# Reordered first loads on two queues, and a last stage with half of its rows normalised on GpSimd

**Trace summary.** How to read it: one execution, slowest core, us unless ns; L and a number is a source line. 1 busy time by engine, 2 the same in 40 slices (tenths; PEclk the granted TensorE clock), 3 DMA queues, 4 the chain that set the end, 5 groups by cost and what they waited for, 6 DMA issues and landing times. The chain is left out here.

```text
span 3316.6 us, 55744 instructions
## 1 busy us (share of the span) xinstructions
PE 2947.1 (89%) x16342; PEld 1650.9 (50%) x16343; DVE 2332.5 (70%) x4582; ACT 976.1 (29%) x2134; POOL 1949.2 (59%) x1967
## 2 busy tenths in 40 slices
PE   7999968888888888888779999999869999999991
PEld 6888842222222222222256666666536666666661
DVE  5888868888888888888669999999833222322236
ACT  5888840000000000000046666666511111111111
POOL 4656669999999999999644655556422222222220
PEclk9999989999999999999989999999979999999996
DMA  3555551221121122122033333333222222222236
GB/s 114 179 179 171 171 189 48 57 68 51 51 79 51 51 68 55 51 54 75 23 100 119 107 102 95 106 117 113 75 75 46 44 45 45 46 44 45 46 46 209
DMA packets 310643, 282.68 MB, mean 85 GB/s; under 512 B 72512, under 2 KB 292160, under 8 KB 310592
## 3 DMA queue, kind: packets, MB, share of 16 engines
q1 hardware_dynamic: 263104, 222.13, 23.1%
q0 software_dynamic: 25728, 34.75, 6.1%
q10 hardware_dynamic: 21760, 25.17, 2.3%
HBM read 153.64 MB, written 128.33 MB: 85 GB/s over the span
## 5 line engine op out<-in xcount | busy, mean ns | idle before, releaser
L896 PE MATMUL sc_state<-sc_z,nident 64*64 64x512 f32 x2040 | 548.6, 607 | 147.8 <-POOL sc_z L839 127.5
L839 POOL TENSOR_TENSOR sc_z<-sc_u,sc_coef 128x512 f32<-128x512 f32 x510 | 538.5, 1056 | 92.6 <-DVE sc_u L881 92.6
L896 PE MATMUL sc_state<-sc_x,ident 64*64 64x512 f32 x2048 | 553.0, 610 | 26.4 <-POOL sc_x L818 20.7
L1817 POOL DMA_INDIRECT x_d<-e_y,e_to x136 | 212.1, 1559 | 598.8 <-ACT e_y L1798 577.0
L818 POOL TENSOR_TENSOR sc_x<-sc_kv 128x512 f32<-128x512 f32 x512 | 540.2, 1055 | 12.1 <-DMA sc_kv<-coef_d 12.1
L896 PE MATMUL sc_o_p<-sc_r_prod,ident 64*64 64x512 f32 x2048 | 540.1, 592 | 0.0
L873 DVE TENSOR_TENSOR sc_prod<-sc_state,sc_coef 128x512 f32<-128x512 f32 x510 | 352.2, 691 | 165.2 <-PE sc_state L896 113.0
L896 PEld LDWEIGHTS sc_state<-sc_z,nident 64*64 64x64 f32 x2040 | 114.0, 131 | 583.5 <-issue 583.5
L1832 DVE COPY e_h_t<-e_ht_p 128x512 f32<-128x512 f32 x136 | 94.1, 692 | 418.4 <-PE e_ht_p L1763 418.4
L964 ACT COPY sc_o<-sc_o_p 128x256 f32<-128x256 f32 x64 | 20.7, 375 | 1167.2 <-PE sc_o_p L896 1167.2
L857 DVE TENSOR_TENSOR sc_r_prod<-sc_state,sc_coef 128x512 f32<-128x512 f32 x512 | 348.5, 681 | 1.7 <-PE sc_state L896 1.7
(11 more groups left out here) (243 smaller groups left out, 5274.0 us busy)
## 6 DMA issues: line engine op xcount, KB each, us to landing
coef_d<-coef SPq DMA_DIRECT2D x64, 768.0 KB, 4.4
sc_coef<-coef_d SPq DMA_DIRECT2D x32, 1024.0 KB, 5.7
e_x<-xs_d SPq DMA_DIRECT2D x136, 128.0 KB, 2.0
sc_kv<-coef_d SPq DMA_DIRECT2D x64, 256.0 KB, 6.6
bg_in<-bg_d SPq DMA_DIRECT2D x32, 512.0 KB, 3.9
m_send_row<-x_d SPq DMA_DIRECT2D x64, 256.0 KB
x_in<-in_x_dram SPq DMA_DIRECT2D x32, 256.0 KB, 5.2
bg_d<-gate SPq DMA_DIRECT2D x64, 128.0 KB, 1.7
```

The source lines that it names most:

```text
L839: pool.tensor_tensor(wide(z[:, h]), by_i(u[:, :, h]), by_j(coef[:, slot(r, B_)]), ALU.mult).then_inc(z_ok[h], 1)
L896: last = pe.matmul(dst[to * HP:(to + 1) * HP], weights[rows, row * HP:(row + 1) * HP], src[rows], start=start, stop=stop, skip_group_check ...
L1817: pool.indirect_dma_start(x2_d, bass.IndirectOffsetOnAxis(to[:, m, 0:1], 0), y[:, s], None, compute_op=ALU.add).then_inc(added, 16)
```

**Starting point.**

| what | value |
|---|---|
| median of 3 runs | 3327.34 us (3322.1 to 3328.66) |
| profiled execution, its own time | 3318.48 us |
| profiled execution, its span | 3316.6 us |
| TensorE busy in the span | 2947.1 us, 89% |
| VectorE busy | 2332.5 us, 70% |
| GpSimd busy | 1949.2 us, 59% |
| ScalarE busy | 976.1 us, 29% |
| first TensorE matmul of the weights' preparation | starts at 18.41 us |
| `finish`, first load issued | at 3257.79 us |

**Task.**

```python
xr = hidden_states + delta * x_r            # the same for xw, xk, xv, xa
r = xr @ W_r
log_w = -softplus(-(tanh(xw @ w_lora_a) @ w_lora_b + w_lora_bias)) - 0.5
k = xk @ W_k;  v = xv @ W_v
a = sigmoid(xa @ a_lora_a @ a_lora_b + a_lora_bias)
g = sigmoid(r @ g_lora_a) @ g_lora_b + g_lora_bias
...
x = _layernorm(x + attn(x));  x = _layernorm(x + xattn(x, ctx));  x = _layernorm(x + ffn(x))   # eps 1e-5, no weights
```

**Change tried.** In `project`, x of the first batch is issued first on SyncE's queue, followed by W_r, the gate's first matrix, the mixing vectors and the two raw lora matrices; ScalarE's queue issues W_k, W_v, g_b, the second lora matrices and the six broadcast rows ahead of ScalarE's own work. The one count becomes three semaphores: TensorE starts on W_r and the gate's matrix alone, VectorE prepares the lora weights after the mixing vectors and raw loras, and signals `prep` once the rest has landed. TensorE transposes the first x before it waits for `prep` and for GpSimd's masks. In `finish`, GpSimd normalises the last two of a group's four row tiles, VectorE the first two; loads and stores wait for both.

```diff
--- before.py
+++ after.py
@@ -184,7 +184,7 @@
 
-        wld, wload = sem("p_wld"), sem("p_wload")
+        w_r_ld, mix_ld, rest_ld = sem("p_w_r_ld"), sem("p_mix_ld"), sem("p_rest_ld")
         zeroed, omx_ok, prep, wrt, wrt_ok, wrg, wrg_ok = (
 ...
@@ -235,7 +235,7 @@
             def _(pe):
-                pe.wait_ge(wload, 1)
+                pe.wait_ge(w_r_ld, 16 * 2)
 
 ...
@@ -248,7 +248,6 @@
                 pe.wait_ge(wrg_ok, 1)
-                pe.wait_ge(prep, 1)
 
 ...
@@ -322,13 +321,23 @@
 
+                turn_x(0, 0, 0)
+                pe.wait_ge(prep, 1)
                 pe.wait_ge(cum_ok, CUMS)
-                turn_x(0, 0, 0)
                 loras(0, 0)
 ...
             def _(act):
+                for n, name in ((1, "W_k"), (2, "W_v")):
+                    act.dma_start(w_rkv[:, n], d["L0_attn_" + name].rearrange("(c p) n -> p c n", p=P)).then_inc(rest_ld, 16)
+                act.dma_start(g_b[:], d["L0_attn_g_lora_b"]).then_inc(rest_ld, 16)
+                act.wait_ge(zeroed, 1)
+                act.dma_start(wa_b[0:RL, 0:C], d["L0_attn_w_lora_b"]).then_inc(rest_ld, 16)
+                act.dma_start(wa_b[RL:2 * RL, C:], d["L0_attn_a_lora_b"]).then_inc(rest_ld, 16)
+                for t, name in ((bias_wa[:, 0], "w_lora_bias"), (bias_wa[:, 1], "a_lora_bias"), (bias_g[:], "g_lora_bias"),
+                                (kk_row[:], "k_k"), (ka_row[:], "k_a"), (rk_row[:], "r_k")):
+                    act.dma_start(t, vec(name).unsqueeze(0).broadcast_to([P, C])).then_inc(rest_ld, 16)
                 act.wait_ge(wrt, 1)
 ...
@@ -421,23 +430,6 @@
             def _(sp):
-                for n, name in enumerate(("W_r", "W_k", "W_v")):
-                    sp.dma_start(w_rkv[:, n], d["L0_attn_" + name].rearrange("(c p) n -> p c n", p=P)).then_inc(wld, 16)
-                sp.dma_start(lora_raw[:, :, 0:RL], d["L0_attn_w_lora_a"].rearrange("(c p) n -> p c n", p=P)).then_inc(wld, 16)
-                sp.dma_start(lora_raw[:, :, RL:], d["L0_attn_a_lora_a"].rearrange("(c p) n -> p c n", p=P)).then_inc(wld, 16)
-                sp.dma_start(ga[:], d["L0_attn_g_lora_a"].rearrange("(c p) n -> p c n", p=P)).then_inc(wld, 16)
-                sp.dma_start(g_b[:], d["L0_attn_g_lora_b"]).then_inc(wld, 16)
-                for n, m in enumerate(MIX):
-                    sp.dma_start(mix_w[:, n], vec("x_" + m).rearrange("(c p) -> p c", p=P), allow_slow_non_contiguous=True).then_inc(wld, 16)
-                for t, name in ((bias_wa[:, 0], "w_lora_bias"), (bias_wa[:, 1], "a_lora_bias"), (bias_g[:], "g_lora_bias"),
-                                (kk_row[:], "k_k"), (ka_row[:], "k_a"), (rk_row[:], "r_k")):
-                    sp.dma_start(t, vec(name).unsqueeze(0).broadcast_to([P, C])).then_inc(wld, 16)
-                sp.wait_ge(zeroed, 1)
-                sp.dma_start(wa_b[0:RL, 0:C], d["L0_attn_w_lora_b"]).then_inc(wld, 16)
-                sp.dma_start(wa_b[RL:2 * RL, C:], d["L0_attn_a_lora_b"]).then_inc(wld, 16)
-                sp.wait_ge(wld, 16 * 20)
-                sp.sem_inc(wload, 1)
-
                 def load_x(b, s):
 ...
@@ -475,6 +467,12 @@
                 load_x(0, 0)
+                sp.dma_start(w_rkv[:, 0], d["L0_attn_W_r"].rearrange("(c p) n -> p c n", p=P)).then_inc(w_r_ld, 16)
+                sp.dma_start(ga[:], d["L0_attn_g_lora_a"].rearrange("(c p) n -> p c n", p=P)).then_inc(w_r_ld, 16)
+                for n, m in enumerate(MIX):
+                    sp.dma_start(mix_w[:, n], vec("x_" + m).rearrange("(c p) -> p c", p=P), allow_slow_non_contiguous=True).then_inc(mix_ld, 16)
+                sp.dma_start(lora_raw[:, :, 0:RL], d["L0_attn_w_lora_a"].rearrange("(c p) n -> p c n", p=P)).then_inc(mix_ld, 16)
+                sp.dma_start(lora_raw[:, :, RL:], d["L0_attn_a_lora_a"].rearrange("(c p) n -> p c n", p=P)).then_inc(mix_ld, 16)
                 load_x(1, 1)
 ...
@@ -489,15 +487,15 @@
                     dve.sem_inc(bonus_st[s], 32)
-                dve.wait_ge(wload, 1)
+                dve.wait_ge(mix_ld, 16 * 7)
                 dve.tensor_scalar(omx[:], mix_w[:], -1.0, 1.0, ALU.mult, ALU.add).then_inc(omx_ok, 1)
-                dve.tensor_scalar(oma_row[:], ka_row[:], -1.0, 1.0, ALU.mult, ALU.add)
                 dve.wait_ge(omx_ok, 1)
 ...
                         dve.tensor_scalar(w_lora[:, 0, c, col], lora_raw[:, c, col], omx[:, n, c:c + 1], None, ALU.mult)
-                        last = dve.tensor_scalar(w_lora[:, 1, c, col], lora_raw[:, c, col], mix_w[:, n, c:c + 1], None, ALU.mult)
-                last.then_inc(prep, 1)
+                        dve.tensor_scalar(w_lora[:, 1, c, col], lora_raw[:, c, col], mix_w[:, n, c:c + 1], None, ALU.mult)
+                dve.wait_ge(rest_ld, 16 * 11)
+                dve.tensor_scalar(oma_row[:], ka_row[:], -1.0, 1.0, ALU.mult, ALU.add).then_inc(prep, 1)
 
 ...
@@ -1865,7 +1863,7 @@
         stored = [sem(f"f_stored{i}") for i in range(RING)]
-        eps_ok, bn_ok, mv_ok, lv_ok, rstd_ok, res_ok, passed = (sem("f_" + n) for n in "eps bn mv lv rstd res passed".split())
+        eps_ok, bn_ok, mv_ok, lv_ok, rstd_ok, res_ok, res2_ok, passed = (sem("f_" + n) for n in "eps bn mv lv rstd res res2 passed".split())
         NG = NT // GRP
 ...
@@ -1876,6 +1874,7 @@
                         sp.wait_ge(res_ok, g - RING + 1)
+                        sp.wait_ge(res2_ok, g - RING + 1)
                     sp.dma_start(x2[:, g % RING], x2_v[:, g * GRP:(g + 1) * GRP]).then_inc(ld[g % RING], 16)
 ...
@@ -1899,7 +1898,7 @@
                         dve.wait_ge(stored[r], g // RING * 16)
-                    for n in range(GRP):
+                    for n in range(GRP // 2):
                         last = dve.tensor_scalar(res[:, r, n], x2[:, r, n], mv[:, r, n, 0:1], rstd[:, r, n], ALU.subtract, ALU.mult)
 ...
@@ -1909,6 +1908,17 @@
 
+            @block.gpsimd
+            def _(pool):
+                for g in range(NG):
+                    r = g % RING
+                    pool.wait_ge(rstd_ok, g + 1)
+                    if g >= RING:
+                        pool.wait_ge(stored[r], g // RING * 16)
+                    for n in range(GRP // 2, GRP):
+                        last = pool.tensor_scalar(res[:, r, n], x2[:, r, n], mv[:, r, n, 0:1], rstd[:, r, n], ALU.subtract, ALU.mult)
+                    last.then_inc(res2_ok, 1)
+
             @block.scalar
 ...
@@ -1916,6 +1926,7 @@
                     act.wait_ge(res_ok, g + 1)
+                    act.wait_ge(res2_ok, g + 1)
                     act.dma_start(out_v[:, g * GRP:(g + 1) * GRP], res[:, g % RING]).then_inc(stored[g % RING], 16)
 ...
```

**Estimate beforehand.** The start was taken as bound by the last of 20 loads and the preparation after it, the last stage by VectorE, then DMA. Saving 8 + 5 = 13 us from 3327.34 gave 3314 us, range 3306 to 3321.

**Effect.** The kernel needs nearly the same time, 0.33% less.

The changed kernel takes 3312.91 us (median of 7 runs, 3308.99 to 3316.53) against 3323.71 us for the kernel before on the same chips (7 runs, 3320.8 to 3328.66): a ratio of 0.9967, 95% interval 0.9956 to 0.9978, or 10.8 us less, with 7.3 to 14.6 us inside the interval.

The account below looks back on a forecast made before the run.

Parts of the forecast that it names:

- the same two terms: Start of the kernel, 8 us less, plus last stage, 5 us less (2 to 8); together 13 us.
- The gain at the start reaches the end: Both ends of the kernel: a barrier or the end stands behind each, so savings should reach the total.
- The start, 8 us (6.5 to 9.5), loras near 16.3 us: Kernel start: with issues shared by two queues, the loras start near 16.3 us instead of 24.58, 8 us less.
- with the same 5.6 us and a little VectorE work: Kernel start: 5.6 us after the last load's issue, as before, plus some VectorE work, `prep` comes at about 16 us.
- the 10 us assumed: Kernel start: with two queues sharing the issues, the last load leaves at about 10 us instead of 12.85.
- That two queues are what makes the start earlier: Kernel start: two queues share the issues of 20 loads, so the last leaves at about 10 us, not 12.85.
- GpSimd keeps up: Last stage: two GpSimd passes a group fit easily, even at 1.2 us each; a two-input pass takes 0.72 us.
- The feared 2 us a pass: Last-stage rival: GpSimd takes 2 us or more a tile, total about 3334 us; slower by over 0.2% got 0.04.
- Transfers become the limit, near 360 GB/s and 2.9 us a group: Last stage: VectorE's 2.45 us a group would need 428 GB/s, so DMA limits and only 5 us is saved.
- The DMA share of 1.02: Last stage before the change: transfers already showed this share at 332 GB/s, read as DMA being near its limit.
- the 5: Last stage: half of the about 10 us taken from VectorE becomes a saving, 5 us (2 to 8).

Follow-up runs that it names:

- the kernel with loras at 16.30: The changed kernel with the last stage storing only the first two of each group's four row tiles; 3306.40 us in one execution.

**Why the prediction was right, and where its terms were off.**

The kernel became 10.8 us faster (7.3 to 14.6), and the main causes are two that add. The larger, by the traces 6.2 us against 4.9, is at the start: TensorE's and ScalarE's 6.2 us of preparing weights and turning the first x now run while the last loads still arrive, so the loras of the first batch, TensorE's first products with the low-rank weights, start at 18.34 us instead of 24.58. With the order of TensorE's waits put back and all else changed they started at 24.53. With the new first loads alone the kernel took 8.3 us less (5.3 to 11.3). The smaller is the last layernorm, which VectorE alone had limited at 3.1 us a group and which now runs at the pace of its transfers, 2.74 us a group, 53.9 us in all instead of 58.8. Alone it brought 5.6 us (2.7 to 8.6). The prediction was 13 us, 3314 us in all, from the same two terms. Both mechanisms were right; in each term two sizes were off and partly made up for each other, and that part is luck.

- **The gain at the start reaches the end.** This held. The stretch from the loras to the start of the scan's last output copy took 1623.4 us before and after, and the kernel with only the new first loads was faster by 5.3 to 11.3 us in eleven runs.
- **The start, 8 us (6.5 to 9.5), loras near 16.3 us.** The traces show 6.24 us in the changed kernel and 18.34; two other kernels with the same start have 16.98 and 16.30. The step that missed is "with the same 5.6 us and a little VectorE work": it gave the loads the landing time of the old single queue. The last load was issued earlier than the 10 us assumed, at 8.63, and landed later, after 9.1 us instead of 5.6, at 17.7. Ahead of it the second raw lora matrix on SyncE's queue, issued at 7.93 us, landed 8.5 us later beside the eleven loads of ScalarE's queue, while it takes 2.2 us when all loads go over one queue. VectorE's work behind that is 1.8 us and was ready for the last load only 0.3 us after this had landed, so both loads would have had to land sooner. In the kernel with loras at 16.30 the same two loads took 7.0 and 6.5 us.
- **That two queues are what makes the start earlier.** The prediction began its sum with the shared issues, and this was the weaker half of the reason. With all loads back on one queue, in the new order, the loras still started at 19.32 us. With two queues but TensorE's preparation behind the last wait, they started at 24.53, and the kernel's ratio to before rose from 0.9967 to 0.9986, about what the last stage brings alone (0.9983). The order of waits is worth the gain; the second queue adds 1 to 3 us to it, and without that order nothing.
- **GpSimd keeps up.** The prediction allowed 1.2 us a pass where a two-input pass had taken 0.72, and a pass took 1.22 us in the median. That is two thirds more than the two-input pass, but two of them still fit into a group of 2.74 us. They fit narrowly, not easily: with half of the stores left out GpSimd ran all its passes without a break, at 2.52 us a group. The feared 2 us a pass did not come.
- **Transfers become the limit, near 360 GB/s and 2.9 us a group.** The mechanism held: with a quarter of the bytes left out and everything else kept, the period fell from 2.74 to 2.54 us. The rate was higher than assumed, 384 GB/s and 2.74 us a group; the trace of the kernel before already touched 382 GB/s in slices of 0.6 us, from which 2.74 us could have been estimated. The DMA share of 1.02 was no sign of a limit: in the kernel before, VectorE never waited for a load after the first, and with half of the stores left out the share was 0.99 at 314 GB/s. Whether the rate as such or the landing time of a load in a ring of four buffers sets the 2.74 us was not separated. The stage won 4.9 us where 5 were forecast, but the 5 did not follow from the forecast's own period: 0.2 us in 16 groups is 3.2 us. With the measured period it is 0.36 us in 15 groups, 5.4 us, close to the 4.9. Two steps that missed a little, rate and sum, offset each other, and the near hit of this term is luck.

The Trainium skill, in "DMA: Bandwidth & Descriptors", section "Where 436 GB/s comes from", names about 358 GB/s as what HBM lets one core have, and says that this side binds for transfers between HBM and SBUF. This trace disagrees with that as a ceiling: 384 GB/s over 12 us, loads from and stores to HBM together, with one core at work. The same page's section "Measured" has 425 GB/s for 16 MB loaded by a single core with the other idle, and the trace agrees with that as an upper bound.

**What to carry to other kernels.**

Before sharing issues between queues, look at what stands behind the common wait: work that needs only the first of the loads should wait for those alone, and here that reordering was worth the start's gain while the second queue added 1 to 3 us. With a second queue issuing beside them, small loads that gate the next step can land later, not sooner (here 8.5 us instead of 2.2); give the step its own semaphore and look at which load ends its wait. And when one engine's work is halved in a streaming stage, take the bytes of a period over the best rate seen (here 1.05 MB over 382 GB/s) as the floor before booking the whole saving, and look at all the next limits: here transfers at 2.74 us, VectorE at 2.54 and GpSimd at 2.52 us a group lay within 0.2 us.

**What the runs showed of the hardware.**

- A GpSimd tensor_scalar over 128x256 float32 with one input, two operations and two per-row operands took 1.22 us in the median (1.215 to 1.403). The two-input tensor_tensor operations of the same size took 0.62 to 0.75 us in the mean in the same kernel. One input was not cheaper. The Trainium skill, "GPSIMD Engine Reference", section "Engine selection", puts one-input work on GpSimd at roughly line rate. This trace disagrees for this form: 1.22 us is three times the 0.40 us of VectorE's pass.
- VectorE's tensor_scalar ranged from 379 to 413 ns while GpSimd was idle, and up to 651 ns with GpSimd running its passes beside it (mean 451 against 402). The cost, 32 passes of 49 ns or 1.6 us, lay in the shadow of the transfers.
- The same 64 KB load took 2.2 to 3.3 us to land in kernels with a single queue, and 6.5 to 8.5 us in four executions with a second queue issuing 128 KB broadcasts beside it, although nothing had been added to the bytes.
- The same untouched stages, about 1,610 us long, took from 1607.8 to 1616.4 us in seven profiled executions. A single profile per kernel would have put a change of 10.8 us down as one of 4.6.
